# A selective-scan kernel on eight cores: order of SyncE's loads and ScalarE's takes, GpSimd's multiply by C at lag three, four C buffers

## The diff under test

GpSimd multiplies by C three steps behind its B product instead of two (`C_LAG`), and TensorE sums three steps behind instead of two (`LAG`). There are four C buffers instead of three; room comes from `delta`, whose low half has one buffer instead of two and so gets a further wait when it is filled. SyncE issues, in round g, the B load of g, then reloads of pieces, then the C load of g-1; before it was B of g, C of g, reloads. The reload of a counted piece comes three rounds after its count instead of four. ScalarE takes products out of PSUM at later blocks of a step, those of steps 10 and 15 one step later, and counts after block 1 instead of block 2. Steps of `SUMS_AT` and some of the tile turns move by one to three.

```diff
@@ -29,21 +29,21 @@
 EPS = 1e-5
 SP_CLIP = 40.0
 W = 2 * DS
-LAG = 2
+LAG = 3
 RING = 5
 HALVES = 2
 KH = KI // HALVES
 PAIRS = DS // 2
 STEPS_PER_UNIT = HALVES * PAIRS
 BLOCKS = 4
-B_RING, C_RING = 2, 3
+B_RING, C_RING = 2, 4
 X_RING = 4
 PIECES = 4
 PIECE = NT // PIECES
 FIND_RING, COUNT_RING = PIECES, 2
 EARLY_TILES = 8
-EARLY_RING = 16
-C_LAG = 2
+EARLY_RING = FIND_RING + COUNT_RING + 10
+C_LAG = 3
 GATE_AFTER = 7
 SILU_AFTER = 5
 FLAG_UNIT = UNITS - 1
@@ -56,13 +56,16 @@
          15: [("t0", 0), ("t1", 0)]}
 MAKE = (2, 0, 9, 0)
 LATE_MAKE = (0, 0, 9, 0)
-GRAB = (0, 1, 0, 9)
+LATE_STEPS = (10, 15)
+
+GRAB = (0, 0, 1, 9)
+GRAB_LATE = (1, 9, 0, 0)
 
 SOFT_AT = {(8, 0): (0, 0), (8, 1): (0, 1), (8, 2): (1, 0), (8, 3): (1, 1), (9, 0): (2, 0), (9, 1): (2, 1),
            (13, 0): (0, 2), (13, 1): (0, 3), (13, 2): (1, 2), (13, 3): (1, 3), (14, 0): (2, 2), (14, 1): (2, 3)}
 STEP_SIZES = {9: (0, 1), 14: (2, 3)}
 
-SUMS_AT = {(9, 2): (0, 0, 0), (9, 3): (0, 0, 1), (1, 2): (-1, 1, 0), (1, 3): (-1, 1, 1)}
+SUMS_AT = {(10, 2): (0, 0, 0), (10, 3): (0, 0, 1), (2, 2): (-1, 1, 0), (2, 3): (-1, 1, 1)}
 POOL_TWO = (1, 5, 9, 13)
 GATHER_UNITS = 6
 
@@ -87,13 +90,13 @@
 FIND_AT = find_steps()
 
 GATHER_LATER, MOMENTS_LATER, NORM_LATER = 2, 3, 4
-TURN_AT = {i: (i // TC - 2) * STEPS_PER_UNIT + (12, 12, 15, 15)[i % TC] for i in range(EARLY_TILES, NT)}
+TURN_AT = {i: (i // TC - 2) * STEPS_PER_UNIT + 12 for i in range(EARLY_TILES, NT)}
 
 COUNT_STEPS = [n * STEPS_PER_UNIT + s for n in range(UNITS) for s in range(STEPS_PER_UNIT)
                if n >= GATHER_UNITS or s % 2 == 0][:NEYE * PIECES]
 COUNT_AT = {g: p for p, g in enumerate(COUNT_STEPS)}
 
-FIND_RELOAD, COUNT_RELOAD = 3, 4
+FIND_RELOAD, COUNT_RELOAD = 3, 3
 
 
 def slot_of(p):
@@ -189,7 +192,8 @@
         self.xs = [c.take(KI * T).rearrange("p (k n) -> p k n", k=KI) for _ in range(2)]
         self.zs = [c.take(KI * T).rearrange("p (k n) -> p k n", k=KI) for _ in range(2)]
         self.y_tok = c.take(TC * KH * P).rearrange("p (q n) -> p q n", q=TC)
-        self.delta = [c.take(KI * T).rearrange("p (k n) -> p k n", k=KI) for _ in range(2)]
+        self.delta_low = c.take(KH * T).rearrange("p (k n) -> p k n", k=KH)
+        self.delta_high = [c.take(KH * T).rearrange("p (k n) -> p k n", k=KH) for _ in range(2)]
         self.u = c.take(KI * T).rearrange("p (k n) -> p k n", k=KI)
         self.b_bc = [c.take(2 * T) for _ in range(B_RING)]
         self.c_bc = [c.take(2 * T) for _ in range(C_RING)]
@@ -384,7 +388,7 @@
     plan = Plan(again)
     index = plan.index
     ident, hb, x_in, x_pre, xs, zs = lay.ident, lay.hb, lay.x_in, lay.x_pre, lay.xs, lay.zs
-    delta, u, y_tok, yg, res, proj, state = lay.delta, lay.u, lay.y_tok, lay.yg, lay.res, lay.proj, lay.state
+    u, y_tok, yg, res, proj, state = lay.u, lay.y_tok, lay.yg, lay.res, lay.proj, lay.state
     b_bc, c_bc, a_neg = lay.b_bc, lay.c_bc, lay.a_neg
     conv_w = [a[:, 0:KI * TAPS].rearrange("p (k a) -> p k a", k=KI) for a in lay.small]
     conv_b = [a[:, KI * TAPS:KI * (TAPS + 1)] for a in lay.small]
@@ -427,6 +431,12 @@
 
         return sum(2 if vector_blocks(o) == BLOCKS - 2 else 3 for o in range(g + 1))
 
+    def delta_half(n, half):
+        return lay.delta_high[n % 2] if half else lay.delta_low
+
+    def delta(n, j):
+        return delta_half(n, j // KH)[:, j % KH]
+
     def state_of(g, b):
         n, s = divmod(g, STEPS_PER_UNIT)
         half, pair = divmod(s, PAIRS)
@@ -454,9 +464,8 @@
         if p >= COUNT_RING:
             queue.wait_ge(counted, p - COUNT_RING + 1)
         else:
-            for o in range(EARLY_TILES):
-                if slot_of(PIECES * o) == FIND_RING:
-                    queue.wait_ge(made, index["f", o] + 1)
+            o = max(q for q in range(PIECES * EARLY_TILES) if slot_of(q) == FIND_RING + p)
+            queue.wait_ge(made, index["f", o // PIECES] + 1)
         queue.dma_start(lay.counts[p % COUNT_RING].rearrange("p (b n) -> p b n", b=PIECE),
                         eye_source(p)).then_inc(count_ld[p % COUNT_RING], 16)
 
@@ -490,7 +499,7 @@
             weights.load_projections(sp, t, 0)
             for b in range(2):
                 sp.dma_start(x_in[b], xt_scr[b].rearrange("p (k n) -> p k n", k=KD)).then_inc(x_ld[b], 16)
-        for g in range(UNITS * STEPS_PER_UNIT):
+        def load_b(g):
             n, s = divmod(g, STEPS_PER_UNIT)
             first = 2 * (s % PAIRS)
             if s == 0:
@@ -499,11 +508,19 @@
                 sp.wait_ge(bu_ready, g - B_RING + 1)
             sp.dma_start(b_bc[g % B_RING], bc_scr[n, first:first + 2].rearrange("(o s) t -> o (s t)", o=1).to_broadcast([P, 2 * T])
                          ).then_inc(b_ld[g % B_RING], 16)
+
+        def load_c(g):
+            n, s = divmod(g, STEPS_PER_UNIT)
+            first = DS + 2 * (s % PAIRS)
             if g >= C_RING:
                 sp.wait_ge(hc_pool, g - C_RING + 1)
                 sp.wait_ge(hc_vector, vector_times_c(g - C_RING, BLOCKS))
-            sp.dma_start(c_bc[g % C_RING], bc_scr[n, DS + first:DS + first + 2].rearrange("(o s) t -> o (s t)", o=1)
+            sp.dma_start(c_bc[g % C_RING], bc_scr[n, first:first + 2].rearrange("(o s) t -> o (s t)", o=1)
                          .to_broadcast([P, 2 * T])).then_inc(c_ld[g % C_RING], 16)
+
+
+        for g in range(UNITS * STEPS_PER_UNIT):
+            load_b(g)
             if not again:
                 for i in range(EARLY_TILES, NEYE - 1):
                     if FIND_AT[i] + FIND_RELOAD == g:
@@ -512,6 +529,9 @@
                 p = COUNT_AT.get(g - COUNT_RELOAD)
                 if p is not None and p + COUNT_RING < NEYE * PIECES:
                     load_count(sp, p + COUNT_RING)
+            if g:
+                load_c(g - 1)
+        load_c(UNITS * STEPS_PER_UNIT - 1)
 
     def tensor_program(pe):
         def make(kind, n):
@@ -640,7 +660,7 @@
                 todo = plan.step(n, s)
                 g = n * STEPS_PER_UNIT + s
                 for b in range(BLOCKS):
-                    for _ in range((LATE_MAKE if s in (10, 15) else MAKE)[b]):
+                    for _ in range((LATE_MAKE if s in LATE_STEPS else MAKE)[b]):
                         if todo:
                             make(*todo.pop(0))
                     if s % PAIRS == LAG and b == 0:
@@ -715,9 +735,13 @@
             elif kind[0] == "d":
 
                 j = int(kind[1])
-                if n >= 2:
+                if n and j < KH:
+
+                    act.wait_ge(u_ready, HALVES * (n - 1) + 1)
+                    act.wait_ge(da_ready, BLOCKS * (STEPS_PER_UNIT * (n - 1) + PAIRS))
+                elif n >= 2:
                     act.wait_ge(u_ready, HALVES * (n - 1))
-                a = nc.scalar.activation(delta[n % 2][:, j], bank, ACT.Relu, scale=-1.0,
+                a = nc.scalar.activation(delta(n, j), bank, ACT.Relu, scale=-1.0,
                                          bias=lay.clip_dt[n // NCH][:, j:j + 1])
             elif kind[0] == "t":
                 a = nc.scalar.activation(yg[:, int(kind[1])], bank, ACT.Copy)
@@ -812,7 +836,7 @@
             nc.scalar.activation(zs[n % 2], zs[n % 2], ACT.Silu).then_inc(silu_z_done, 1)
 
         def softplus(f, j, n):
-            block = delta[n % 2][:, j]
+            block = delta(n, j)
             if f == 1:
                 act.wait_ge(taken, took("d" + str(j), n))
                 nc.scalar.activation(block, block, ACT.Exp, scale=-1.0, bias=lay.clip).then_inc(soft, 1)
@@ -893,10 +917,14 @@
             softplus_pair(0, 0)
             softplus_pair(0, 2)
 
+        late = []
         for n in range(UNITS):
             front = n + 1 < UNITS
             for s in range(STEPS_PER_UNIT):
                 todo = plan.step(n, s)
+                if s in LATE_STEPS:
+                    late, todo = todo, late
+                    assert not todo
                 g = n * STEPS_PER_UNIT + s
                 if s % PAIRS == 0:
                     act.wait_ge(delta_ready, KI * n + KH * (s // PAIRS + 1))
@@ -912,7 +940,7 @@
                     elif g:
                         act.wait_ge(scanned, BLOCKS * (g - 1) + b + 1)
                     _, st, k = state_of(g, b)
-                    nc.scalar.activation(da_ps[:, b], delta[n % 2][:, k], ACT.Exp,
+                    nc.scalar.activation(da_ps[:, b], delta(n, k), ACT.Exp,
                                          scale=a_neg[n // NCH][:, k, st:st + 1]).then_inc(da_ready, 1)
                     if (s, b) in SUMS_AT:
                         back, half, i = SUMS_AT[s, b]
@@ -927,17 +955,23 @@
                             after(*p)
                         else:
                             softplus(f, j, n + 1)
+                    for _ in range(GRAB_LATE[b]):
+                        if not late or s in LATE_STEPS:
+                            break
+                        p = late.pop(0)
+                        take(*p)
+                        after(*p)
                     for _ in range(GRAB[b]):
```

(13 more changed lines are left out.)

## The program it belongs to

```python
x1 = x.reshape(B, C, H * W)
x1 = jnp.einsum('ij,bcj->bci', spiral_eye, x1).transpose(0, 2, 1)
x2 = jnp.flip(x1, axis=1)
m1 = _mamba(_layernorm(x1, ln_gamma, ln_beta), ...)
m2 = _mamba(_layernorm(x2, ln_gamma, ln_beta), ...)
out1 = jnp.einsum('ij,bcj->bci', despiral_eye, m1.transpose(0, 2, 1)).reshape(B, C, H, W)
out2 = jnp.einsum('ij,bcj->bci', despiral_r_eye, m2.transpose(0, 2, 1)).reshape(B, C, H, W)
out = jnp.einsum('oc,bchw->bohw', conv_w, jnp.concatenate([out1, out2], axis=1)) + conv_b[None, :, None, None]

def _mamba(...):
    ...
    def step(h, inp):
        xt, dtt, Bt, Ct = inp
        dA = jnp.exp(dtt[:, :, None] * A)
        h = h * dA + (dtt * xt)[:, :, None] * Bt[:, None, :]
        return (h, jnp.einsum('bds,bs->bd', h, Ct))
    ...
    y = y * jax.nn.silu(z)
    return y @ out_proj
```

## Baseline

| | before |
|---|---|
| time, median of 3 (lowest to highest) | 3167.69 us (3166.5 to 3174.44) |
| profiled execution, its own time | 3180.27 us |
| its span, slowest core; fastest core | 3178.4 us; 3137.0 us |
| busy: PE, DVE, ACT, POOL | 1724.8, 1748.1, 1514.4, 1757.6 us |
| share of the span: PE, DVE, ACT, POOL | 54%, 55%, 48%, 55% |
| DMA | 501.18 MB, 158 GB/s on average |
| granted TensorE clock, mean of the core | 0.719 |

### Profiler output for the unedited kernel

The page is one execution under the profiler, slowest core; times in us unless marked ns, Lnnn a source line. Parts: engine busy times, 40 slices in busy tenths (PEclk is TensorE's granted clock), DMA queues, the critical chain, the costliest instruction groups (busy, mean ns, idle before and its releaser), DMA issues. The chain is left out here.

```text
span 3178.4 us, 26752 instructions; the slowest of 8 cores (3137.0 to 3178.4 us)
## 1 busy us (share of the span) xinstructions
PE 1724.8 (54%) x8290; PEld 1151.3 (36%) x8290; DVE 1748.1 (55%) x1915; ACT 1514.4 (48%) x3302; POOL 1757.6 (55%) x706
## 2 busy tenths in 40 slices
PE   4567676767666444445445445435545544354564
PEld 2244444444544233233233323323332422332453
DVE  0478777777777354454454454444454444454594
ACT  3566666666565433433433434334444344344362
POOL 0467777777788454454444444444444444454494
PEclk9678787878787667667667657657667676676676
DMA  9567766677766344344334344443443443433442
GB/s 277 160 204 212 232 218 206 219 209 218 228 196 186 126 133 136 122 140 140 127 132 144 116 131 139 133 152 119 136 150 120 144 141 105 154 122 117 126 146 90
DMA packets 150543, 501.18 MB, mean 158 GB/s; under 512 B 20560, under 2 KB 30032, under 8 KB 150384
## 3 DMA queue, kind: packets, MB, share of 16 engines
q1 hardware_dynamic: 132240, 472.90, 46.7%
q10 hardware_dynamic: 14304, 20.06, 1.9%
q0 software_dynamic: 3840, 6.32, 0.7%
HBM read 484.53 MB, written 14.68 MB: 157 GB/s over the span
## 5 line engine op out<-in xcount | busy, mean ns | idle before, releaser
L1028 POOL TENSOR_TENSOR arena<-arena 128x2048 f32<-128x2048 f32 x256 | 1157.6, 4522 | 195.4 <-issue 193.4
L1087 DVE TENSOR_TENSOR_SCAN da_ps<-da_ps,arena 128x512 f32<-128x512 f32 x728 | 908.4, 1279 | 263.2 <-ACT da_ps L915 177.7
L980 POOL TENSOR_TENSOR arena<-arena 128x512 f32<-128x512 f32 (+1 forms) x256 | 369.7, 1444 | 1074.9 <-ACT arena L780 768.5
L1087 DVE TENSOR_TENSOR_SCAN arena<-da_ps,arena 128x512 f32<-128x512 f32 x296 | 377.5, 1276 | 1018.2 <-ACT da_ps L915 1017.7
L618 PE MATMUL y_ps<-arena 128*128 128x128 f32 x4096 | 664.9, 325 | 245.1 <-POOL arena L980 147.1
L757 ACT ACTIVATE arena<-arena 128x1024 f32<-128x1024 f32 x192 | 202.7, 1056 | 1157.8 <-DMA arena<-spiral_dram 697.4
L618 PEld LDWEIGHTS y_ps<-arena 128*128 128x128 f32 x4096 | 593.1, 171 | 387.3 <-POOL arena L980 167.3
L915 ACT ACTIVATE da_ps<-arena 128x512 f32<-128x512 f32 x1024 | 683.5, 682 | 17.4 <-ACT arena L695 0.5
L1093 DVE TENSOR_TENSOR arena<-da_ps,arena 128x512 f32<-128x512 f32 x728 | 468.8, 673 | 0.0
L567 PE MATMUL g_ps<-arena 128*128 128x512 f32 x512 | 307.6, 744 | 198.3 <-ACT arena L705 89.6
L577 PE MATMUL g_ps<-arena 128*128 128x512 f32 x512 | 264.8, 666 | 68.9 <-ACT arena L723 67.8
(11 more groups left out here) (81 smaller groups left out, 1294.5 us busy)
## 6 DMA issues: line engine op xcount, KB each, us to landing
arena<-bc_scr SPq DMA_DIRECT2D x512, 512.0 KB, 6.2
arena<-spiral_dram SPq DMA_DIRECT2D x256, 512.0 KB, 8.5
arena<-despiral_dram SPq DMA_DIRECT2D x128, 512.0 KB, 7.0
tok_scr<-arena ACTq DMA_DIRECT2D x16, 512.0 KB, 3.0
xt_scr<-arena ACTq DMA_DIRECT2D x8, 512.0 KB, 7.9
arena<-xt_scr ACTq DMA_DIRECT2D x8, 512.0 KB, 4.9
arena<-in_proj_dram SPq DMA_DIRECT2D x2, 512.0 KB, 12.3
arena<-out_proj_dram SPq DMA_DIRECT2D x2, 512.0 KB, 12.9
```

Of the source, the lines that this page charges most:

```text
L980: nc.gpsimd.tensor_tensor(h, h, c_bc[g % C_RING][:, T:].unsqueeze(1).to_broadcast([P, BLOCKS - first, T]), ALU.mult).then_inc(hc_pool, 1)
L1028: nc.gpsimd.tensor_tensor(hb[g % RING].rearrange("p (s k) t -> p s k t", s=2), both, rows_b, ALU.mult).then_inc(bu_ready, 1)
L1087: nc.vector.tensor_tensor_scan(h, da_ps[:, b], hb[g % RING][:, b], where[:, st, k:k + 1], ALU.mult, ALU.add).then_inc(scanned, 1)
```

## Expected

It took the kernel to be bound by a loop through a DMA, not by VectorE or GpSimd. Minus 800 us late and 30 to 50 us early, 3168 - 840 gave about 2330 us, range 2220 to 2480.

## Measured

Faster: a run takes 34.2% less time than it did.

The kernel after takes 2082.62 us (2077.57 to 2099.49), against 3167.1 us before: the ratio is 0.6584, 95% interval 0.6544 to 0.6623. It is faster by 1085 us; the forecast said 2330 us, with 2220 us as the lower end. Times in this text are medians over all runs of a kernel, while ratios and their intervals leave out the runs in which one die had a lower granted clock or which were over 1.5% longer than the shortest.

What follows compares the result with a forecast made beforehand.

Steps and rivals of the forecast that it cites:

- the loop: From about 1000 to 3020 us, counted pieces load behind a C load awaiting GpSimd's multiply, making a step 14.1 us.
- the size of the late step: The 143 counting steps, about 1000 to 3020 us, fall from 14.1 to about 8.5 us, minus 800 us.
- the early stage: Between 200 and 1000 us, another 30 to 50 us, as a burst of four pieces goes out with more slack.
- the moved takes and the single low delta buffer: ScalarE's moved takes and delta's single low half cost little, as ScalarE is busy 5.7 us a step.
- the lag as a condition: Four C buffers and GpSimd's multiply at lag three, with load changes, give the piece 8 to 16 us.
- The other side: GpSimd never gets ahead, pieces stay late, C loads stall VectorE: 0.5 us more in 143 steps, about 3240 us; slower 0.03.

## Looking back

### Why the prediction was wrong in size and right in its main mechanism

**The main cause of the outcome.** From unit 6 on, ScalarE counts a piece in each step. SyncE issued that piece only behind a C load which waited for GpSimd's multiply of the step just scanned, and that multiply waited for a save of ScalarE (L780) in the very step in which the piece was to be counted. So the load lay inside the step. In the kernel before, GpSimd's waits for that save are (total us, times, longest us):

```profile
POOL arena L980 <- ACT arena L780: 768.5, 114, 13.5
```

ScalarE's idle time before its counts was 1157.7 us before and 75.2 us after. With the reload one round earlier as the only change the kernel took 2411.4 us, with that and SyncE's new order (B load, pieces, then the C load of the round before) 2100.8 us, and with the whole change 2082.6 us, from 3167.1 us. The timing of SyncE's loads is the gain. TensorE's granted clock rose along with it, from 0.719 to 0.843, but in a variant with a third B buffer an execution at 0.74 to 0.76 took 2394.7 us and two at about 0.80 took 2408.7 and 2420.0 us, so the clock doesn't look like a cause.

**Right: the loop.** The prediction said that a step from unit 6 on is long because of this loop through a load, and read it from one step of the trace. The runs bear it out: three different edits, the reload distance, the order, and the lags with a fourth C buffer, each give the piece more time, and the late step of 14.0 us becomes 8.9, 8.2 and 10.5 us.

**Wrong: the size of the late step.** The term was "14.1 to about 8.5 us, minus 800 us". The step came to 7.30 us by the starts of GpSimd's products, and the stage gave 969 us; the 169 us between the two are the largest part of the 247 us between 2330 and 2083 us. The failure was the yardstick: the early stage's step of 8.8 us was taken as what a step costs without the loop, less part of the waits for counted pieces. It was itself held by the same queue, at another place: B loads stood behind a C load that waited for GpSimd's multiply and behind up to five pieces. One B load went out at 569.03 us and landed 11.5 us later, and its product started at 580.68 us, after 4.45 us idle. In the early stage of the kernel before, GpSimd's waits for B come to 2.0 us a step (us, times, of 94 products before 960 us):

```profile
  issue: 188.9, 38
```

When the reload distance alone was changed, these waits appeared in the late stage too, 393 us in 118 waits over the whole run, and the late step stopped at 8.9 us, near what had been forecast for the whole change. A fourth C buffer on top of that brought the late step to 7.58 us, pieces moved ahead of the C load to 7.72 us, and the new order to 7.46 us. A better yardstick stood in the same profile: GpSimd is busy 6.8 us a step and VectorE 6.7 us, and behind the last count a step took 6.9 us. The forecast had named all three and used none of them for its sum.

**Wrong: the early stage.** The prediction gave it 30 to 50 us, for a burst of pieces that goes out with more slack. It gave 104 us (8.79 to 7.70 us a step). The new order alone brought the step to 7.55 us, the reload distance alone to 8.42 us, and the lags with the fourth C buffer alone to 8.82 us. The new order is not the only way: with the old order, the reload distance and the fourth C buffer together brought 7.36 us. Unit 15 gave 12 us more, which no term held. 169 us, about 64 us (104 less the middle of 30 to 50) and 12 us make up the miss, but for rounding.

**Right: the moved takes and the single low delta buffer cost little.** With ScalarE's reads of PSUM put back to their old places in the kernel after, it took 2085.1 us (ratio 0.6568, against 0.6584). The split delta together with a third B buffer left the time where it was (2411.4 and 2414.3 us), so it cost nothing that shows either, unless the buffer made up for it; it was not tried by itself.

**Not borne out: the lag as a condition.** The prediction counted the lag of three and the fourth C buffer among what gives the piece its time. With the new order and distance they were not needed: 2100.8 us without them, 2085.1 us with them (old takes in both), intervals overlapping. By themselves, with the old loads, they left 643.0 us of waits before the counts and a time of 2651.4 us. The fourth C buffer can stand in for the new order, though: with the reload distance it took 2112.3 us in the old order. The edits overlap in effect, so gains measured from the kernel before can't be added (762 us for the distance alone and 971 us for the order alone, but 1073 us for both).

**The other side** was that GpSimd never gets ahead, so that pieces still come late, and that C loads behind the pieces stall VectorE; it was priced at 3240 us. The time did not come near it. Its second half is real in small: VectorE waits 101.6 us for C loads in the kernel after, in 42 waits, and the trace of the kernel before has no such wait. The late waits for pieces mostly went.

The Trainium skill, in Perfetto Trace Analysis, section Optimization Strategy, advises finding the gaps of the engine that one wants to speed up and the semaphore behind each, and then making that dependency start sooner or end faster. The runs agree: the 1157.7 us of gaps before the counts led to a load, and the load one round earlier took 762 us off. The same section says that a gap that repeats on an engine that should be full can mean too few buffers for the next tile. With the reload distance changed, that held for a fourth C buffer (2411.4 to 2112.3 us) and not for a third B buffer (2414.3 us), though it was GpSimd's product of B that waited: the buffer that was short belonged to the load in front of it.

What stays open: whether the lags are worth the 16 us between 2100.8 and 2085.1 us (with them GpSimd waits 106.5 us for TensorE's sums in the kernel after, and not at all for them in the kernel before), how the wait of the C load and the transfer of the pieces share the 393 us, and whether an order that has VectorE wait less for C would take more off than the 2082.6 us of the whole change.

### What to carry to other kernels

When loads share one issuing program, each waits for every wait ahead of it, so follow the load back to what held the instruction before it, and only then add buffers. Put the loads whose slots are free long before use ahead of those that must wait for the step just computed, and count in steps how long a load has from its release to its use. Then look at the loads that were moved back, for they may have a wait of their own. If a wait disappears, bound the new step from below by the busy time of the fullest engine and the cleanest stretch of the trace (here 6.8 and 6.9 us a step, with 7.3 us measured). Another stage serves only when its own waits are taken out first: here 8.8 us a step held 2.0 us of waits of GpSimd for B.

### What was not expected of the hardware

In the late stage the profiled core moved 259 GB/s at a DMA share of 0.87, where it had moved 132 GB/s at 0.40, and the loads did not all pay for it. B loads landed in a median of 7.2 us before, when they stood behind the C load and the pieces, and 5.8 us after (the longest took 13.9 and 15.4 us). C loads went the other way, from 4.6 to 7.9 us, now that they stand behind the pieces, and the pieces to be counted went from 5.7 to 7.1 us. All three kinds are of 512 KB. What was issued just ahead of a load seems to weigh at least as much as the total traffic; that is argued from these medians, and no run tested it alone.
